# Row numbers of the first two batches read once, and two weight quarters requested later on ScalarE's queue

## The diff under test

SyncE reads the row numbers of batches 0 and 1 into registers once, and the requests for a1, f2 and b1 of these batches (f2 of batch 1 too) use them; before, each request read its own. ScalarE requests the third and fourth quarter of wi after the rounding of x's first half in its stream, and no longer before it.

```diff
--- before.py
+++ after.py
@@ -169,10 +169,21 @@
             def load_wi(j):
                 sp.dma_start(raw[:, j * FJ * D:(j + 1) * FJ * D], wi[:, j, :]).then_inc(in_wi[j - 1], 16)
 
+            first_rows = []
+
+            def load_first_factors():
+                sp.wait_ge(in_idx, 16)
+                first_rows.extend(row0(u) for u in range(2))
+                for u in range(2):
+                    sp.dma_start(a1_raw[:, 0, u, :],
+                                 a1_table[bass.ds(first_rows[u], 1), :, :].rearrange("a p n -> (a p) n"))\
+                        .then_inc(in_a1[0], 16)
+                load_f2(0)
+                load_b1(0)
+                load_b1(1)
+
             def load_a1(p):
-                if p < 2:
-                    sp.wait_ge(in_idx, 16)
-                else:
+                if p >= 2:
 
                     sp.wait_ge(a1_ready, p - 1)
                 for u in range(2):
@@ -181,12 +192,10 @@
                         .then_inc(in_a1[p % 2], 16)
 
             def load_b1(b):
-                if b < 2:
-                    sp.wait_ge(in_idx, 16)
-                else:
+                if b >= 2:
 
                     sp.wait_ge(b1_ready, b if b > 2 else 1)
-                row = row0(b)
+                row = first_rows[b] if b < 2 else row0(b)
                 src = b1_table[bass.ds(row, 1), :, :].rearrange("a p n -> (a p) n")
                 if b == 1:
                     sp.dma_start(expert_raw[:, 0:F], src).then_inc(in_b1_second, 16)
@@ -256,10 +263,7 @@
             load_first_x(1)
             load_first_wi(1)
             load_wi(1)
-            load_a1(0)
-            load_f2(0)
-            load_b1(0)
-            load_b1(1)
+            load_first_factors()
             load_biases()
             load_wo()
             load_f2(1)
@@ -812,9 +816,9 @@
 
             load_idx()
             load_table()
+            round_x(0, 0)
             load_wi(2)
             load_wi(3)
-            round_x(0, 0)
             round_x(0, 1)
             round_first_wi()
             round_wi(1)
```

## The computation

```python
def L0(x, ids):
    h = x @ wi.T + 2 * (x @ common_wi_a.T) @ common_wi_b.T + 2 * lora(x, experts_wi_a[ids], experts_wi_b[ids])
    h = relu(h)                                  # 8 x 256 x 1024
    return h @ wo.T + 2 * (h @ common_wo_a.T) @ common_wo_b.T + 2 * lora(h, experts_wo_a[ids], experts_wo_b[ids])

def L1(x, idx):
    g = gelu(x @ fc1_w.T + fc1_b)                # 8 x 256 x 1024
    return concat([g @ fc2_w.T + fc2_b, g @ experts_w[idx].T + experts_b[idx]])   # 192 + 64 columns

x = x + L0(x, itok_B_0_7)
x = x + L1(x, itok_B_0_15)
```

## Baseline

| what | value |
|---|---|
| median of 3 runs | 215.91 us (215.85 to 216.53) |
| the profiled execution: its time, its span | 216.33 us, 214.4 us |
| granted TensorE clock | 1.0 |
| PE busy | 204.3 us, 95% |
| VectorE, ScalarE busy | 142.4 us, 66%; 118.8 us, 55% |
| a quarter of wi requested by ScalarE (256 KB), request to landing | 4.9 us |
| f2 of a batch (480 KB), median of eight, request to landing | 4.6 us |

### Its profile

How to read it: one execution, slowest core, us unless ns; L and a number is a source line. 1 busy time by engine, 2 the same in 40 slices (tenths; PEclk the granted TensorE clock), 3 DMA queues, 4 the chain that set the end, 5 groups by cost and what they waited for, 6 DMA issues and landing times.

```text
span 214.4 us, 3331 instructions
## 1 busy us (share of the span) xinstructions
PE 204.3 (95%) x1225; PEld 179.6 (84%) x1225; DVE 142.4 (66%) x217; ACT 118.8 (55%) x192; POOL 0.2 (0%) x4
## 2 busy tenths in 40 slices
PE   6899859989999999999999999999999999999994
PEld 2578749978798999988889989988888899988894
DVE  1679999996766593984565687985752767527512
ACT  3577874656846655439546385628553453348800
POOL 0000000000000000000000000000000000000000
PEclk9999999999999999999999999999999999999999
DMA  4996853067000008062150300254000000001002
GB/s 145 303 356 197 300 182 108 2 192 251 8 0 3 0 18 267 5 188 99 38 161 0 92 2 3 98 147 147 0 0 0 3 0 0 3 0 66 32 3 98
DMA packets 8258, 18.84 MB, mean 88 GB/s; under 512 B 2226, under 2 KB 2738, under 8 KB 7986
## 3 DMA queue, kind: packets, MB, share of 16 engines
q1 hardware_dynamic: 7952, 18.10, 26.9%
q10 hardware_dynamic: 290, 0.52, 0.7%
HBM read 16.52 MB, written 2.10 MB: 87 GB/s over the span
## 4 chain that ended last, share of the span: by engine, by line
PE 87%; DVE 3%; DMA 2%; SPq 2%; issue 2%; ACT 2%; ACTq 0%
PE ps_c L304 7%; PE ps_c L305 7%; PE ps_c L306 7%; PE ps_d L305 7%; PE ps_d L304 7%; PE ps_d L306 7%; PE ps_b L306 6%; PE ps_b L305 6%; PE ps_b L304 6%; PE ps_a L327 6%; PE ps_a L331 6%; PE ps_a L337 6%; PE ps_w L377 3%; PE ps_a L351 3%; DMA f_raw<-f_dram 2%
## 5 line engine op out<-in xcount | busy, mean ns | idle before, releaser
L305 PE MATMUL ps_b<-h_lo,w_hi 128*128 128x256 f32 x128 | 36.2, 283 | 0.0
L304 PE MATMUL ps_b<-h_hi,w_hi 128*128 128x256 f32 x128 | 36.2, 283 | 0.0
L306 PE MATMUL ps_b<-h_hi,w_lo 128*128 128x256 f32 x128 | 36.2, 283 | 0.0
L1026 DVE SCALAR_TENSOR_TENSOR w_sum<-ps_w,wo_raw 128x512 f32<-128x512 f32 x32 | 22.0, 687 | 14.5 <-PE ps_w L377 14.3
L754 ACT ACTIVATE g_full<-ps_c,bias_sb 128x512 f32<-128x512 f32 x32 | 22.0, 686 | 14.9 <-PE ps_c L306 14.9
L738 ACT ACTIVATE w_hi<-w_sum 128x512 fp32r<-128x512 f32 x32 | 19.7, 629 | 17.4 <-DVE w_sum L1026 16.7
L1037 DVE SCALAR_TENSOR_TENSOR h_lo<-ps_a,h_hi 128x512 fp32r<-128x512 f32 x28 | 18.9, 686 | 14.1 <-ACT h_hi L745 14.0
L1043 DVE TENSOR_TENSOR g_lo<-g_full,g_hi 128x512 fp32r<-128x512 f32 x28 | 19.1, 688 | 13.7 <-ACT g_hi L764 13.7
L745 ACT ACTIVATE h_hi<-ps_a 128x512 fp32r<-128x512 f32 x28 | 15.8, 592 | 21.6 <-PE ps_a L351 21.6
L305 PE MATMUL ps_d<-g_lo,fc_hi 128*128 128x256 f32 (+1 forms) x80 | 25.7, 321 | 0.0
L304 PE MATMUL ps_d<-g_hi,fc_hi 128*128 128x256 f32 (+1 forms) x80 | 25.7, 321 | 0.0
(11 more groups left out here) (106 smaller groups left out, 351.2 us busy)
## 6 DMA issues: line engine op xcount, KB each, us to landing
f_raw<-f_dram SPq DMA_DIRECT2D x8, 480.0 KB, 4.6
b_raw<-b_dram SPq DMA_DIRECT2D x7, 512.0 KB, 4.4
expert_raw<-experts_in_dram SPq DMA_DIRECT2D x8, 256.5 KB, 3.1
x_raw<-x_dram SPq DMA_DIRECT2D x8, 256.0 KB, 4.3
out_dram<-x SPq DMA_DIRECT2D x7, 256.0 KB, 2.0
wo_raw<-wo_dram SPq DMA_DIRECT2D x1, 1024.0 KB, 6.5
raw<-fc_dram SPq DMA_DIRECT2D x1, 1024.0 KB, 7.5
raw<-fc_dram SPq DMA_DIRECT2D x1, 768.0 KB, 6.9
```

The costliest lines, as they stand in the source:

```text
L304: pe.matmul(acc, w[0], v[0], start=start, stop=False, skip_group_check=True)
L305: pe.matmul(acc, w[0], v[1], start=False, stop=False, skip_group_check=True)
L306: return pe.matmul(acc, w[1], v[0], start=False, stop=stop, skip_group_check=True)
L1026: dve.scalar_tensor_tensor(out=w_sum[:, n % 2, :], in0=ps_w[:, :], scalar=ALPHA, in1=wo_raw[:, j, :], op0=ALU.mult, op1=ALU.add).then_inc( ...
```

## Expected

The prediction took the first 17 us as bound by f2's chain from SyncE's queue: f2's lead of about 0.6 us, less some 0.1 us for crowding, gives 0.5 us, kept by later stages; 215.4 us, range 214.5 to 216.3.

## Timing with the edit

Change in run time: +0.84%.

| | before | after |
|---|---|---|
| median of 20 runs | 216.53 us (215.60 to 218.66) | 218.97 us (216.71 to 221.54) |
| ratio, after to before | | 1.0084 [1.0055, 1.0114] |
| the profiled execution: time, span, granted clock | 216.33 us, 214.4 us, 1.0 | 218.14 us, 216.2 us, 1.0 |
| f2: request, request to landing | 6.28 us, 4.79 us | 5.63 us, 7.29 us |
| first fold on TensorE | 14.11 us | 15.95 us |

The medians are of all runs; the ratio leaves out four runs of the changed kernel that took over 1.5% more than its fastest. The kernel became slower by 0.84%; the forecast was 215.4 us.

The account below looks back on a forecast made before the run.

Parts of the forecast that it names:

- Where the kernel is bound: First 17 us: a chain from SyncE's queue over f2's request, landing, rounding and rest sets the first fold; f2's lead passes on.
- f2's request: SyncE's queue: with row numbers read ahead, f2's request at 6.28 us comes 0.3 to 0.7 us earlier.
- f2's transfer: f2's data take 4.79 us to land; the quarters and both b1 crowding f2 cost some 0.1 us.
- b1's own lead: SyncE's queue: b1 and its second copy gain more than f2 from reading ahead, but f2 sets the chain.
- The quarters of wi: Two quarters moved from 1.35 us to behind the rounding at 3.46 free queues for x's second half; crowding shares some 0.1 us.
- TensorE's wait: TensorE's 0.83 us wait around x's second half vanishes, but it only reaches the fold early, so nothing is added.
- The way to the other side: Late quarters make ScalarE start f2 later than 11.10 us, or f2 itself takes 5.8 us; then about 216.6 us.

## Afterwards

### Why the prediction was wrong

The forecast was 215.4 us; 218.97 us was measured, 1.0084 [1.0055, 1.0114] of before. The main cause is that f2 (the 480 KB of low-rank factors that the first fold waits for) lands later although it is requested earlier, because b1 and the other requests behind it on SyncE's queue now follow it too closely: with two reads of row numbers put back between the requests, for nothing but the distance, f2 landed 1.51 us sooner than in the changed kernel and the kernel took 1.0014 [0.9980, 1.0048] of before. On top of that TensorE dropped to its lower clock in 14 of 20 runs, and with its waits in the first 33 us filled it did so in none of 12. Of the miss of 3.57 us, 0.62 are in the starting point: the forecast set out from a median of 215.91 us over 3 runs, and 20 runs gave 216.53.

- Where the kernel is bound. The forecast said that the chain from f2's request over its landing, ScalarE's rounding and VectorE's rest sets the first fold, and that a lag of f2 is carried on. That held: in the profiled executions f2 landed 1.85 us later, the first fold came 1.84 us later, and the time was 1.81 us longer at full clock.
- f2's request. It was to come 0.3 to 0.7 us earlier; it came 0.65 us earlier (5.63 us, before 6.28).
- f2's transfer. This step failed. It was put at the 4.79 us of the trace before, plus some 0.1 us for the quarters of wi and both b1 crowding it; it took 7.29 us, and 6.67 and 6.8 us in two kernels with the same requests and only matmuls on zeros added. So the crowding was named, and its 0.1 us was 1.9 to 2.5 us. The 4.79 us were measured with b1 (512 KB) requested 1.1 us behind f2 and its second copy 2.25 us behind. Reading the row numbers once takes the reads out from between these requests as well, and b1 and its copy follow after 0.53 and 1.06 us. With these two and all behind them held until f2 had landed, f2 took 5.47 us (the kernel, short of wo, took 225.55 us in its one run); with two reads put back for nothing, one ahead of each b1 request, it took 5.76 us, and the kernel 1.0014 [0.9980, 1.0048] of before. With the row numbers read once and the quarters of wi at their old place, f2 took 6.12 us and the kernel 1.0090 [1.0055, 1.0125] of before; with the two reads put back there too, 5.31 us and 0.9991 [0.9966, 1.0016]. So most of the loss hangs on that distance. The change forecast as a gain, b1's own lead, was the price.
- The quarters of wi. They shared that 0.1 us. Alone they made f2 take 5.28 us, 0.49 us more, and the kernel took 1.0048 [1.0004, 1.0092] of before. With the quarters off the queues, x's second half took 3.8 us and not 5.4, and f2, which they then met, took longer. The Trainium skill's "DMA: Bandwidth & Descriptors", in "Issuing engines are not separate DMA queues", says that transfers started by different engines run on the same 16 DMA engines and interleave. The trace agrees: the quarters are on ScalarE's queue, x and f2 on SyncE's, and moving the quarters moved both.
- TensorE's wait. It was to vanish with no gain. The 0.83 us ahead of x's second half did vanish, but 1.15 us for wi's second quarter came in its place, and the wait for f2 grew from 0.38 to 1.67 us.
- The way to the other side. The forecast named two: the quarters landing so late that ScalarE starts f2 late, or f2 taking 5.8 us beside them, with 216.6 us (5.8 us behind a lead of 0.6 would have been a lag of 0.4 us, or 216.3). The first did not come: ScalarE had the quarters behind it and sat idle for 1.21 us until f2 landed. The second had the direction and the place right and not the size: f2 took 7.29 us, mostly because of what was behind it on its own queue.
- The clock, which the forecast left out without a reason. This step failed too. In 14 of 20 runs of the changed kernel the mean granted clock was below 0.997; without the four longest these took 219.2 us in the median, the six at full clock 217.1 us, and runs of the kernel before at full clock, made beside the experiments, 216.2 us. So an estimate from these medians is about 0.9 us for late data (217.1 less 216.2), and another 2.1 us in runs with the fall (219.2 less 217.1). With the row numbers read once and the quarters at their old place, a trace caught the fall: the granted clock went from 2.4 to 1.2 GHz near 31 us, after TensorE had been busy for 1.30 of 3 us, and back near 38 us, and the lag of the folds grew from 0.71 to 3.26 us over it. The Trainium skill's "TensorE: Matmul & The Clock Gate", in "What's actually happening", says that the gate has two levels and follows how busy the engine has been; the granted clocks of 1.00 and 0.50 agree. With 24 matmuls on zeros in the waits near 9, 15 and 25 to 33 us, and f2 as late as 12.3 us, all 12 runs kept the full clock and the kernel took 1.0021 [1.0002, 1.0040] of before; with only the waits from 25 us on filled, 4 of 10 runs lost it and the ratio was 1.0063 [1.0030, 1.0096].

Open: why the clock falls in some runs of one kernel and not in others, and why more often with the change. In the profiled execution of the kernel before, TensorE was busy for 1.31 of the same 3 us and the clock stayed at 1.00:

```profile
27.00:30.00 3.00, 1.31 (x11) 1.14 (x10) 2.89 (x5) 1.69 (x4) 0.00 (x0) 1.00 0.43 153
```

The kernel before has waits of 1.03, 1.69 and 0.76 us between 22 and 32 us, the changed kernel 1.06, 1.66 and 0.76 us a little later, and the clock fell in about a quarter of the runs of the first (17 of 62) and in 14 of 20 of the second. Filling the earlier waits as well kept it up; which of the waits is decisive was not tried one by one. How long the earlier waits are does not decide it: the kernel with the row numbers read once and the quarters at their old place had only 0.79 and 0.59 us of waits between 8 and 17 us, and all four of its runs lost the clock; the kernel before with f2 requested 1.1 us later had 1.25 us, and 1 of 12 did. f2's landing is known from one trace of each kernel. The two reads put back hold up the biases and wo as well as b1 (wo was requested at 9.20 us with them, at 8.48 in the changed kernel), so which of the requests behind f2 costs it most was not separated.

### What to carry to other kernels

Time saved between requests on one queue brings the later requests forward more than the first (here f2 by 0.65 us, b1 by 1.24, its second copy by 1.84): before counting a transfer's lead as a gain, look at what will now follow it closely, and leave the distance that the critical one needs. A median is to be read beside the granted clock of every run, since a profiled run at full clock, as the one here (218.14 us), does not show what the runs with the fall lose. Waits on TensorE can also cost time through its clock: here 14 of 20 runs lost it, and none of 12 once the waits were filled with matmuls on zeros.

### What was not expected of the hardware

- Requests behind a transfer on the same queue lengthen it: f2's 480 KB took 6.67 to 7.29 us with b1 0.53 us behind it, 5.76 us with b1 1.1 us behind, and 5.47 us with nothing behind, the quarters of wi at the same place each time. The Trainium skill's "DMA: Bandwidth & Descriptors", in "Two DMAs through the same engine are not ordered", says that descriptors of one queue of a DMA engine start in order but are pipelined. The numbers here show what requests close behind cost the earlier transfer; that the pipelining is the reason no run shows.
- A later request can be nearly free: in the kernel before, requested at 7.38 us and not at 6.28, f2 took 3.9 us and not 4.79, and landed 0.2 us later.
- The other order of requests moved fewer bytes in the same time: from 5 to 13 us 320 GB/s before and 255 GB/s after. The difference is largest from 5 to 7 us, with 368 and 214 GB/s and the DMA engines busy for 1.00 and 0.85 of the time. What lowers the rate was not tested. The stretches, before and then after:

```profile
5.00:7.00 2.00, 1.67 (x6) 1.05 (x6) 1.08 (x3) 0.00 (x0) 0.00 (x0) 1.00 1.00 368
```

```profile
5.00:7.00 2.00, 2.00 (x8) 1.57 (x7) 1.51 (x4) 0.94 (x2) 0.00 (x0) 1.00 0.85 214
```
